# Down projection of a mixture-of-experts layer as one unsplit fp32 matmul, with the routing weight multiplied on GpSimd

## What was changed

The product is no longer rounded, split or copied: TensorE multiplies it as it stands, in fp32, with the unsplit fp32 weights, in one matmul per unit. The weights `wd` are no longer split either. The multiplication by the routing weight moves from VectorE's queue to GpSimd's. A slot of the hidden ring is free when its down projection is done, where before it was free once its rest had been subtracted.

```diff
-            wd_hi, wd_lo = early("wd_hi", [P, WIDE], F32R), early("wd_lo", [P, WIDE], F32R)
-            raw = early("raw", [P, 3 * WIDE])
-            w_hi = [early(f"w_hi{n}", [P, S], F32R) for n in range(SPLIT_RING)]
-            w_lo = [early(f"w_lo{n}", [P, S], F32R) for n in range(SPLIT_RING)]
+            wd = early("wd", [P, WIDE])
+            raw = early("raw", [P, 2 * WIDE])
+            kq_split = early("kq_split", [P, 4, S])
...
         @block.gpsimd
-            def split_weighted(k):
-                pool.wait_ge(hi_full, k + 1)
-                if k >= SPLIT_RING:
-                    pool.wait_ge(lo_used, k - SPLIT_RING + 1)
-                pool.tensor_tensor(w_lo[k % SPLIT_RING][:, :], hidden[:, k % HIDDEN_RING, :], w_hi[k % SPLIT_RING][:, :].bitcast(F32), ALU.subtract).then_inc(lo_full, 1)
+            def weigh(k):
+                if k % UNITS == 0:
+                    return
+                r = routed_before(k)
+                c = r // CHUNK
+                pool.wait_ge(hidden_full, k + 1)
+                pool.wait_ge(spread_in[c % SPREAD_RING], (c // SPREAD_RING + 1) * 32)
+                slot = hidden[:, k % HIDDEN_RING, :]
+                pool.tensor_tensor(slot, slot, spread[:, c % SPREAD_RING, r % CHUNK, :], ALU.mult).then_inc(weighted, 1)
...
-            for n in range(4):
-                at = slice(n * WIDE // 4, (n + 1) * WIDE // 4)
-                pool.wait_ge(wd_rounded, n + 1)
-                pool.tensor_tensor(wd_lo[:, at], wd_raw[:, at], wd_hi[:, at].bitcast(F32), ALU.subtract).then_inc(wd_split, 1)
-                if n == 1:
-                    inverse_deviation(1)
+            inverse_deviation(1)
...
         @block.scalar      # gate(k), before the SiLU into hidden
-                    act.wait_ge(lo_full, k - HIDDEN_RING + 1)
+                    act.wait_ge(summed, k - HIDDEN_RING + 1)
...
-            def round_weighted(k):
-                if k % UNITS == 0:
-                    act.wait_ge(hidden_full, k + 1)
-                else:
-                    act.wait_ge(weighted, weighted_before(k))
-                if k >= SPLIT_RING:
-                    act.wait_ge(hi_used, k - SPLIT_RING + 1)
-                    act.wait_ge(lo_full, k - SPLIT_RING + 1)
-                act.copy(w_hi[k % SPLIT_RING][:, :], hidden[:, k % HIDDEN_RING, :]).then_inc(hi_full, 1)
...
         @block.vector
-            def weigh(k):      # the same body as GpSimd's now
...
         @block.tensor      # down(k)
-                pe.wait_ge(hi_full, k + 1)
-                pe.matmul(ffn_ps[:, :], wd_hi[:, tile(u)], w_hi[slot][:, :], start=u == 0, stop=False)
-                pe.matmul(ffn_ps[:, :], wd_lo[:, tile(u)], w_hi[slot][:, :], start=False, stop=False).then_inc(hi_used, 1)
-                pe.wait_ge(lo_full, k + 1)
-                pe.matmul(ffn_ps[:, :], wd_hi[:, tile(u)], w_lo[slot][:, :], start=False, stop=u == UNITS - 1).then_inc(lo_used, 1)
+                if u:
+                    pe.wait_ge(weighted, weighted_before(k))
+                else:
+                    pe.wait_ge(hidden_full, k + 1)
+                pe.matmul(ffn_ps[:, :], wd[:, tile(u)], hidden[:, k % HIDDEN_RING, :], start=u == 0, stop=u == UNITS - 1).then_inc(summed, 1)
```

More of the change, by code:

```diff
@@ L46 @@
 HIDDEN_RING = 17
-SPLIT_RING = 4
 DOWN_LAG = 3
@@ L165, in program @@
             spare = early("spare", [P, 1])
-        wg_raw, wu_raw, wd_raw = [raw[:, n * WIDE:(n + 1) * WIDE] for n in range(3)]
+        wg_raw, wu_raw = [raw[:, n * WIDE:(n + 1) * WIDE] for n in range(2)]
         SPREAD = SPREAD_RING * CHUNK * S
         spread = raw[:, 0:SPREAD].rearrange("p (n i s) -> p n i s", n=SPREAD_RING, i=CHUNK)
-        kq_split = raw[:, SPREAD:SPREAD + 4 * S].rearrange("p (n s) -> p n s", n=4)
         K_LO, K_HI, Q_HI, Q_LO = range(4)
@@ L197, in program @@
         w_rounded, w_split = sem("w_rounded"), sem("w_split")
-        wd_rounded, wd_split = sem("wd_rounded"), sem("wd_split")
         attn_rounded, attn_split = sem("attn_rounded"), sem("attn_split")
@@ L205, in program @@
         hidden_full, weighted = sem("hidden_full"), sem("weighted")
-        hi_full, hi_used, lo_full, lo_used = sem("hi_full"), sem("hi_used"), sem("lo_full"), sem("lo_used")
+        summed = sem("summed")
         ffn_free = sem("ffn_free")
@@ L227, in program @@
         XT1, LOGITS, SPREAD_AT = 11, (0, 12), (10, 21)
-        ROUND_W_AT, ROUND_WD_AT, ROUND_ATTENTION_AT = (1, 3, 4), (5, 8, 9, 10), 7
+        ROUND_W_AT, ROUND_ATTENTION_AT = (1, 3, 4), 7
         SPLIT_ATTENTION_AT, QK_AT, VALUES_AT, ROWS_AT = 10, ((12, 13), (19, 21)), (17, 18), (12, 13, 15, 18)
@@ L298, in _ @@
                 load_w(c)
-            sp.dma_start(wd_raw, dram["wd"]).then_inc(wd_in, 16)
+            sp.dma_start(wd[:, :], dram["wd"]).then_inc(wd_in, 16)
             for dst, name in ((bo[:, :], "bo"), (bq[:, :], "bq"), (bk[:, :], "bk"), (wqk_raw[:, :, :], "wqk"), (wv[:, :], "wv"), (wo[:, :], "wo"), (bv[:, :], "bv")):
@@ L398, in _ @@
                 split_w(c)
-            for n in range(4):
-                at = slice(n * WIDE // 4, (n + 1) * WIDE // 4)
-                pool.wait_ge(wd_rounded, n + 1)
-                pool.tensor_tensor(wd_lo[:, at], wd_raw[:, at], wd_hi[:, at].bitcast(F32), ALU.subtract).then_inc(wd_split, 1)
-                if n == 1:
-                    inverse_deviation(1)
+            inverse_deviation(1)
             for k, weighing in STEPS:
                 for w in weighing:
-                    split_weighted(w)
+                    weigh(w)
                 for b in range(B):
@@ L457, in round_w @@
                 act.copy(wu_hi[:, at], wu_raw[:, at]).then_inc(w_rounded, 1)
[L459 to L462, removed]
             def copy_inputs(b):
@@ L479, in gate @@
                 if k >= HIDDEN_RING:
-                    act.wait_ge(lo_full, k - HIDDEN_RING + 1)
+                    act.wait_ge(summed, k - HIDDEN_RING + 1)
                 act.activation(hidden[:, k % HIDDEN_RING, :], gate_ps[k % 2], ACT.Silu).then_inc(gate_free, 1)
-            def round_weighted(k):
-                if k % UNITS == 0:
-                    act.wait_ge(hidden_full, k + 1)
-                else:
-                    act.wait_ge(weighted, weighted_before(k))
-                if k >= SPLIT_RING:
-                    act.wait_ge(hi_used, k - SPLIT_RING + 1)
-                    act.wait_ge(lo_full, k - SPLIT_RING + 1)
-                act.copy(w_hi[k % SPLIT_RING][:, :], hidden[:, k % HIDDEN_RING, :]).then_inc(hi_full, 1)
             def finish_ffn(b):
-                act.wait_ge(lo_used, (b + 1) * UNITS)
+                act.wait_ge(summed, (b + 1) * UNITS)
                 act.wait_ge(qk_lo_full, 2 * B)
@@ L523, in round_qk @@
                     act.wait_ge(misc_full, MISC_READY["xt", B - 1])
-                    act.wait_ge(wd_split, 4)
                     act.wait_ge(attn_split, 2)
@@ L545, in _ @@
                     break
-                for w in weighing[:-1]:
-                    round_weighted(w)
                 if UNITS - 1 + DOWN_LAG in weighing:
@@ L550, in _ @@
                 gate(k)
-                for w in weighing[-1:]:
-                    round_weighted(w)
                 for b in range(B):
@@ L562, in _ @@
                     round_w(2 + ROUND_W_AT.index(k))
-                if k in ROUND_WD_AT:
-                    round_wd(ROUND_WD_AT.index(k))
                 if k == ROUND_ATTENTION_AT:
@@ L588, in exponentials @@
                     else:
-                        act.wait_ge(lo_full, LAST_ROUND + (kb + 1) * PER)
+                        act.wait_ge(summed, LAST_ROUND + (kb + 1) * PER)
                 act.wait_ge(score_full, BANK_READY["score", n, p])
@@ L614, in half_moves @@
                 act.copy(sums_t[:, columns], half_sums_ps[h]).then_inc(sums_moved, 1)
[L617 to L622, removed]
+            exponentials(0, 0)
+            exponentials(0, 1)
             for n in range(NG - 1):
@@ L775, in hide @@
                 V.tensor_tensor(slot, up_ps[k % 2], slot, ALU.mult).then_inc(hidden_full, 1)
-            def weigh(k):
[L778 to L785, removed]
             def add_ffn(b):
@@ L898, in _ @@
                         move_values(b)
[L899 to L902, removed]
+                if UNITS + DOWN_LAG in weighing:
+                    add_ffn(0)
                 if k is None:
@@ L1041, in down @@
                 b, u = divmod(k, UNITS)
-                slot = k % SPLIT_RING
                 if k == 0:
-                    pe.wait_ge(wd_split, 4)
+                    pe.wait_ge(wd_in, 16)
                 if u == 0 and b:
                     pe.wait_ge(ffn_free, b)
-                pe.wait_ge(hi_full, k + 1)
-                pe.matmul(ffn_ps[:, :], wd_hi[:, tile(u)], w_hi[slot][:, :], start=u == 0, stop=False)
-                pe.matmul(ffn_ps[:, :], wd_lo[:, tile(u)], w_hi[slot][:, :], start=False, stop=False).then_inc(hi_used, 1)
-                pe.wait_ge(lo_full, k + 1)
```

(3 more changed lines are left out.)

## What the kernel has to compute

```python
x = LN(x_in)                                   # 16 x 512 x 128
logits -> sigmoid -> 2 of 4 groups, 8 of 32 experts -> topk_w (scaled by 2.5)
g = einsum('th,eih->eti', x, expert_gate)      # 32 experts, inner width 64
u = einsum('th,eih->eti', x, expert_up)
outs = einsum('eti,ehi->eth', silu(g) * u, expert_down)
final = sum over the chosen experts of topk_w * outs
ffn = final + down(silu(x @ shared_gate.T) * (x @ shared_up.T))   # shared expert, width 128
out = x_in + causal_attention_alibi(x, 16 heads of width 8) @ Wo.T + bo + ffn
```

## Where the time went without the edit

| what | value |
|---|---|
| time, median of 3 | 209.54 us (209.42 to 209.92) |
| span of the profiled execution | 208.7 us (slowest of 8 cores; the others 203.4 to 208.5) |
| busy: PE, DVE, ACT, POOL | 179.4, 163.1, 124.3, 124.5 us |
| DVE busy in each 10 us from 50 to 120 | 9.85, 7.94, 8.66, 9.04, 9.18, 9.32, 9.28 us |
| PE instructions in 60 to 120 us | 218 |
| PE busy in each 10 us from 60 to 120 | 9.04, 8.08, 7.95, 8.99, 8.50, 8.29 us |
| POOL busy in each 10 us from 60 to 120 | 6.84, 7.24, 8.38, 6.16, 6.32, 6.35 us |
| granted clock of TensorE from 40 to 140 us | 1.00 |
| DMA from 50 to 70 us | busy share 0.89, then 0.77; 203, then 181 GB/s |
| chain that ended last | PE 39%, DVE 28%, issue 11%, POOL 10%, ACT 8%, DMA 2% |

### Profiler output for the unedited kernel

The page is one execution under the profiler, slowest core; times in us unless marked ns, Lnnn a source line. Parts: engine busy times, 40 slices in busy tenths (PEclk is TensorE's granted clock), DMA queues, the critical chain, the costliest instruction groups (busy, mean ns, idle before and its releaser), DMA issues.

```text
span 208.7 us, 2931 instructions; the slowest of 8 cores (203.4 to 208.7 us)
## 1 busy us (share of the span) xinstructions
PE 179.4 (86%) x906; PEld 116.6 (56%) x906; DVE 163.1 (78%) x295; ACT 124.3 (60%) x241; POOL 124.5 (60%) x123
## 2 busy tenths in 40 slices
PE   6599749796989795889699679899999999999893
PEld 2287437484767454668488445464646456644442
DVE  1436998989988879898997978979798888786312
ACT  2365807456433554564456675878787877787871
POOL 3534832707655766975925788677787868652300
PEclk9856988999999999999999999999999999999998
DMA  5999100089969408643520000303030301000001
GB/s 126 221 287 268 49 0 2 16 192 209 202 169 234 106 13 203 189 113 101 133 71 0 0 0 0 68 15 75 0 79 0 75 0 34 20 0 2 0 3 50
DMA packets 11751, 17.33 MB, mean 83 GB/s; under 512 B 1976, under 2 KB 5432, under 8 KB 11576
## 3 DMA queue, kind: packets, MB, share of 16 engines
q1 hardware_dynamic: 11688, 16.63, 32.4%
q0 software_dynamic: 48, 0.52, 1.1%
HBM read 13.35 MB, written 0.66 MB: 67 GB/s over the span
## 4 chain that ended last, share of the span: by engine, by line
PE 39%; DVE 28%; issue 11%; POOL 10%; ACT 8%; DMA 2%; DVEq 0%; ACTq 0%; POOLq 0%
PE score_pair L1102 9%; POOL w_lo L385 8%; DVE gate_up L807 6%; PE sums_ps L1129 6%; PE quad L1081 5%; DVE hidden L785 5%; ACT kq_rows L508 4%; DVE hidden L775 3%; PE quad L1070 2%; DVE parts L830 2%; ACT hidden L592 2%; PE misc_ps L981 2%; DVE passing L686 2%; PE quad L985 2%; PE quad L987 2%
## 5 line engine op out<-in xcount | busy, mean ns | idle before, releaser
L385 POOL TENSOR_TENSOR w_lo<-hidden,w_hi 128x512 fp32r<-128x512 f32 x34 | 48.4, 1442 | 22.7 <-ACT w_hi L494 21.9
L592 ACT ACTIVATE hidden<-score_pair 128x512 f32<-128x512 f32 x76 | 43.7, 598 | 17.0 <-PE score_pair L1102 14.8
L494 ACT CAST w_hi<-hidden 128x512 fp32r<-128x512 f32 x34 | 21.0, 618 | 28.9 <-DVE hidden L785 28.8
L830 DVE TENSOR_REDUCE parts<-quad 128x4 f32<-128x1024 f32 x28 | 33.8, 1221 | 5.5 <-PE quad L1081 5.5
L416 POOL TENSOR_TENSOR gate_up<-kq_rows,const 128x512 fp32r<-128x512 f32 x31 | 33.5, 1098 | 3.3 <-ACT kq_rows L508 3.3
L1102 PE MATMUL score_pair<-gate_up,kq_rows 120*128 120x512 f32 (+1 forms) x76 | 31.5, 445 | 3.9 <-DVE gate_up L807 2.7
L985 PE MATMUL quad<-xt_hi,gate_up 128*128 128x512 f32 x66 | 28.4, 431 | 5.9 <-DVE hidden L775 5.9
L785 DVE TENSOR_TENSOR hidden<-hidden,raw 128x512 f32<-128x512 f32 x32 | 33.0, 1059 | 0.0
L482 ACT ACTIVATE hidden<-quad 128x512 f32<-128x512 f32 x34 | 20.3, 596 | 18.3 <-PE quad L987 18.1
L775 DVE TENSOR_TENSOR hidden<-quad,hidden 128x512 f32<-128x512 f32 x34 | 23.2, 686 | 9.6 <-ACT hidden L482 6.8
L440 POOL TENSOR_SCALAR_AFFINE_SELECT hidden<-hidden 128x512 f32<-128x512 f32 x28 | 17.8, 635 | 17.1 <-ACT hidden L592 17.1
(11 more groups left out here) (146 smaller groups left out, 277.6 us busy)
## 6 DMA issues: line engine op xcount, KB each, us to landing
raw<-wt_rows SPq DMA_DIRECT2D x32, 256.0 KB, 4.4
kq_rows<-raw SPq DMA_DIRECT2D x24, 128.0 KB, 2.4
raw<-in_wd SPq DMA_DIRECT2D x1, 1088.0 KB, 13.5
raw<-in_wg SPq DMA_DIRECT2D x3, 256.0 KB, 6.5
raw<-in_wu SPq DMA_DIRECT2D x3, 256.0 KB, 8.5
x_rows<-in_x SPq DMA_DIRECT2D x2, 256.0 KB, 4.7
kq_rows<-in_fixed POOLq DMA_DIRECT2D x1, 512.0 KB, 10.4
out<-result SPq DMA_DIRECT2D x1, 256.0 KB, 2.3
```

The lines of the kernel that those rows point to most:

```text
L385: pool.tensor_tensor(w_lo[k % SPLIT_RING][:, :], hidden[:, k % HIDDEN_RING, :], w_hi[k % SPLIT_RING][:, :].bitcast(F32), ALU.subtract).the ...
L592: act.activation(weights[:, kb, :, qb * P:(qb + 1) * P], bank("score", n, p).rearrange("p (j q) -> p j q", j=PER), ACT.Exp).then_inc(score ...
L830: V.tensor_reduce(out[:, (4, 5, 3, None, 2)[r], :], ps.rearrange("p i (j k) -> p j i k", j=PER), AX.XY, ALU.max, negate=True).then_inc(don ...
```

## A guess before measuring

The prediction saw VectorE's weighing and a loop through rings of four as the limit, then TensorE. TensorE's 58 us for 68 gave 10 us less, 3 taken back: 209.5 - 7 = 202.5 us, range 198.5 to 207.5.

## Timing with the edit

The kernel now needs 5.9% less time.

The changed kernel takes 197.56 us (median of 4, 196.72 to 198.53) beside 209.73 us for the kernel before in the same runs: ratio 0.9406, 95% interval 0.9365 to 0.9448, so 12.2 us faster. It was forecast faster, but by 7 us, and the time lies just under the range. The profiled execution spans 195.0 us (before: 208.7).

What follows compares the result with a forecast made beforehand.

Steps and rivals of the forecast that it cites:

- the stretch from 52.4 us on: Weighing stretch, first weighing at 52.4 us to about 120 us: some 68 us, steps 16 to 33, where the change acts.
- 10 us less at best: Weighing stretch: TensorE's work, together 58 us, replaces 68 us, so at best 10 us less.
- 3 us back: Taken off the gain for routing waits on VectorE, spread DMAs and six slower down projections, less the last GpSimd wait.
- a slower tail ahead of the attention: Just ahead of attention: six slower down projections, less the last wait for GpSimd; part of the 3 us taken back.
- what TensorE pays: Down projections: one full fp32 matmul about 0.88 us against 0.70 for three fp32r, 6 us more over 34 units.
- TensorE sets the pace: Weighing stretch: TensorE becomes the limit, 3.16 us per step in steps 17 to 28, 2.28 in 29 to 33.
- GpSimd's cost: Weighing stretch: 32 multiplications of 1.1 to 1.4 us replace 34 subtractions of 1.44; at most 45 us of 68, no limit.
- the relief of VectorE by the move: Weighing stretch: VectorE, over 90% busy for most of it, loses 33 us of weighing work.
- the rings of four: Early weighing steps: a loop of weighing, rounding, subtracting and summing through four-buffer rings sets the 3.8 us period; the change ends it.
- The strongest rival: Full fp32 matmul costs TensorE 1.3 us or more, steps 4 us and more: about 212 us; slower overall given 0.06.

## Review

### Why the prediction was right in direction and too small

The forecast was 202.5 us, with a range of 198.5 to 207.5; the kernel took 197.56.

**The main cause.** The rounding on ScalarE and the subtraction on GpSimd held VectorE back, and through it the whole weighing stretch. Dropping them shortened that stretch from 75.2 to 65.4 us on seven of eight cores. With both put back beside the single fp32 matmul (the routing weight on VectorE), read by nobody and waited for by no matmul, the stretch was 75.4 us again and the kernel took 207.1 us. With a GpSimd subtraction alone put back it was 69.5 us (202.9 us in all). So about 4.2 us come with GpSimd's subtraction alone, and the remaining 5.9 us when the rounding is there too. That the 5.9 us come from the rounding's place ahead of the SiLU in ScalarE's order is read from the traces, in which VectorE's product waited 4.6 us in all for the SiLU; no run moved the rounding by itself. Another 3.0 to 3.3 us come from a second place, ahead of the weighing: with only the split of the down weights put back the kernel took 200.9 us, where it took 197.6.

**Missed: the gain ahead of the weighing.** The prediction looked only at the stretch from 52.4 us on. Four subtractions on GpSimd, of the down weights, also went, with ScalarE's four roundings, and the prediction put them at nothing; together they were worth 3.0 to 3.3 us. They had held VectorE's normalisation of the second sequence at 3.01 us, where it takes 1.11, and on four of eight cores a small routing operation at 1.25 us, where it takes 0.17. The before trace showed both. The Trainium skill, "SBUF — State Buffer", section "Who interferes with whom", says that a VectorE instruction with two SBUF inputs contends with a GpSimd instruction that reads SBUF, that a tensor_scalar can too, and that one with at most one SBUF input outside certain modes doesn't. The traces agree: before the change the product with one input in PSUM took 672 to 693 ns in every instance, the one with both inputs in SBUF 672 to 1806, and the normalisation, a tensor_scalar, took 3.01 us beside two subtractions.

**The step that failed in the sum.** The prediction had "10 us less at best" for the stretch and took 3 us back for waits that stay and for a slower tail ahead of the attention. Nothing was taken back: the stretch lost 9.8 us, and from its start TensorE was busy for 64.5 of 66 us. The tail, from the last product to the attention, became 1.6 us shorter (11.7 to 10.1), not longer. The 3 us had no row behind them. On the profiled core the routing weight's DMA held GpSimd once, for 2.5 us, and VectorE had room for its routing work once it wasn't held.

**Right: what TensorE pays.** One fp32 matmul of 512 columns was put at 0.88 us against 0.70 for three fp32r ones, from eight instructions of the attention on column groups that took 0.99. It moved the chain on by 0.86. TensorE sets the pace afterwards, as forecast.

**Right: GpSimd's cost.** The multiplication was put at 1.1 to 1.4 us and took 1.30.

**Wrong in kind: the relief of VectorE by the move.** The prediction counted 33 us taken from VectorE as what the change brings. With the routing weight back on VectorE and the rest of the change kept, the kernel took 197.6 us, the same as with it on GpSimd. Of the 33 us, 12 were not work but waiting behind GpSimd: the multiplication costs VectorE 20.8 us when GpSimd doesn't subtract. The move alone, with rounding and subtraction kept, took 232.4 us.

**Wrong: the rings of four.** The period of 3.8 us early in the stretch was blamed on a loop through rings of four buffers. With rings of eight in the kernel before the period was 3.8 us still, and the time 210.28 beside 210.17 us. As the traces show it, the loop runs within a step: VectorE's weighing, ScalarE's rounding ahead of its SiLU, the SiLU, VectorE's next product.

**The strongest rival**, a full fp32 matmul of 1.3 us or more, didn't occur: it was 0.86.

The terms found add up to within 1 us: 9.8 in the stretch and 3.0 to 3.3 ahead of it are about 13 us, against 12.2 measured and 13.7 in the one pair of traces.

### What to carry to other kernels

Before you offload a busy engine, ask how much of its busy time is waiting: compare its smallest duration, with no neighbour running, with its mean (675 and 1059 ns here). A helper instruction that nobody waits for can still cost through its place in an engine's order: here a rounding that waited for VectorE stood before a SiLU, and VectorE's next product waited for that SiLU. When a change drops an operation, look for every place in the program where it ran, and not only for the stretch that the change is about.

### What the runs showed of the hardware

- VectorE's instruction of 16 elements per partition took 1.25 us beside a GpSimd subtraction and 0.17 us after it; it ended 0.03 us after GpSimd's instruction.
- A multiplication of 128x512 fp32 with both inputs in SBUF takes 0.68 us on VectorE and 1.30 us on GpSimd. "GPSIMD Engine Reference" in the Trainium skill, section "3.1 Elementwise — side-by-side cycle accounting", has GpSimd 1.96 times as slow as VectorE for a tensor_tensor addition; the traces agree with 1.9.
- A full fp32 matmul (128x128 weights, 512 columns) ran as two instructions and moved the chain on by 0.86 us at the upper clock level (2.4 GHz), a fp32r one by 0.23: a factor of 3.7. One fp32 matmul in place of three fp32r ones cost 0.16 us.
- With an unread GpSimd subtraction beside VectorE's weighing, the granted clock of TensorE fell from its upper level (2.4 GHz) to its lower (1.2 GHz) for a while on two of eight cores. On the profiled one, TensorE was busy for 7.91 us in 70 to 80, and the mean was 0.92 and 0.91 of full speed over 70 to 90, where it was 1.00 in the changed kernel. The weighing stretch of these two took 70.0 us; that of the six others, with the clock at 1.00 throughout, 69.5 to 69.6. So the clock is 0.5 us there.
